# Preparing at the stage borders of a five-layer tower: constants made earlier, two experts layers' weights loaded earlier, and unread products that no longer wait

### What does this kernel compute?

```python
x = s4_tokens(x)                                 # (8, 256, 256): 2048 tokens of 256 numbers, no norm
# gated layer, with residual; xn = layernorm(x)
xc, z = split(xn @ W_in, 2)                      # 512 each
xc = layernorm(silu(causal_conv(xc, 4 taps)), ln_gamma, ln_beta)
xp = xc @ W_xproj                                # 33 columns
delta = clip(softplus(xp[..., :1]), 1e-6, 10);   Bm, Cm = xp[..., 1:17], xp[..., 17:]
A = -clip(softplus(A_param), 0.1, 10)            # (512, 16)
decay = clip(exp(delta[..., None] * A), 1e-6, 1)
y = xc * einsum("bsn,bsin->bsi", Bm * Cm, decay) + xc * D
x = x + (y * silu(z)) @ W_out
# experts 0, with residual: each token goes to one of 8 experts, 256 -> 1024 -> 256, gelu (tanh)
# attention, with residual: 16 heads of 16, causal, rotary, in batches of 256 tokens
# experts 1, with residual: 8 experts with a capacity of 256 tokens, second choice, and a ninth, shared one
```

### What was edited?

1. The gated layer's small inputs are loaded and prepared in s4a: A, the scaled `w_x` (`gwx`) and its two row sums (`c1c0`). The softplus of A is taken by GpSimd and ScalarE.
2. `row_stats` is gone. VectorE takes the statistics of four tiles, then batches 0 and 1's front, then the other twelve tiles (`between`), then batch 0's back.
3. gateb is merged into gatec. The two halves of the partitions are exchanged by products with `ident` on TensorE and not by four transfers, and delta is calculated before the other columns.
4. The first weights of experts 0 (8 of 1,028 KB) are loaded from the last two tiles of gatec on, over `big`, which also holds A's row and half of the exponents.
5. In attention, ScalarE's queue loads the layer's weights, the first load of `h` has two tiles and not four, and four of the nine second weights of experts 1 are loaded behind the first weights; working buffers of attention lie in the place of the other five.
6. In both experts layers the unread products ahead of the first block no longer wait for the stored rows, and are 10 and not 14.

```diff
# pipelined3
     front(1, 1, 0)
+    between()
     back(0, 0, 0)
     with eng.Fori(0, (items - 2) // 2) as i:
         three(2 * i, 0, i)
...
# s4_kernel
+                    a_param, w_x, conv_w, gamma_col, beta_col, a_neg = gate_sources
+                    sp.dma_start(ap_[:], a_param).then_inc(gate_small, 16)
+                    sp.dma_start(wx[:], w_x.rearrange("(c p) n -> p c n", p=P)).then_inc(gate_small, 16)
+                    sp.dma_start(taps[:], conv_w.rearrange("(c p) o k -> p c (o k)", p=P)).then_inc(gate_small, 16)
+                    sp.dma_start(gb[:, 0, :], gamma_col).then_inc(gate_small, 16)
+                    sp.dma_start(gb[:, 1, :], beta_col).then_inc(gate_small, 16)
+                    sp.wait_ge(a_made, 1)
+                    sp.dma_start(a_neg.rearrange("(p c) -> p c", p=P), ap_[:]).then_inc(a_stored, 16)
+                    act.wait_ge(a_steps, 2)
+                    nc.scalar.activation(t1[:], t1[:], ACT.Exp).then_inc(a_steps, 1)
+                    act.wait_ge(a_steps, 3)
+                    nc.scalar.activation(t1[:], t1[:], ACT.Ln, bias=1.0).then_inc(a_steps, 1)
+                    act.wait_ge(gate_small, 80)
+                    for m in range(IC):
+                        nc.scalar.activation(gwx[:, m], wx[:, m], ACT.Copy, scale=gb[:, 0, m:m + 1]).then_inc(gate_loaded, 1)
+                    act.wait_ge(sums_made, 1)
+                    nc.scalar.copy(c1c0[:], r_ps[:, :, 0:XP]).then_inc(gate_loaded, 1)
...
+                    pool.wait_ge(masked, 5)
+                    pool.wait_ge(gate_small, 80)
+                    nc.gpsimd.tensor_scalar(t1[:], ap_[:], 0.0, -2.0, op0=ALU.max, op1=ALU.mult).then_inc(a_steps, 1)
+                    for k in range(2):
+                        nc.gpsimd.tensor_copy(gbs[:, k], spread(gb[:, k, :], 2, P)).then_inc(gb_spread, 1)
+                    nc.gpsimd.tensor_scalar(top[:], ap_[:], 0.0, None, op0=ALU.max).then_inc(gb_spread, 1)
+                    pool.wait_ge(a_steps, 1)
+                    nc.gpsimd.tensor_tensor(t1[:], t1[:], ap_[:], ALU.add).then_inc(a_steps, 1)
...
+                    pool.wait_ge(gb_spread, 3)
+                    pool.wait_ge(a_steps, 4)
+                    nc.gpsimd.tensor_tensor(ap_[:], top[:], t1[:], ALU.add).then_inc(gb_spread, 1)
+                    pool.wait_ge(gb_spread, 4)
+                    nc.gpsimd.tensor_scalar(ap_[:], ap_[:], 0.1, 10.0, op0=ALU.max, op1=ALU.min).then_inc(gb_spread, 1)
+                    pool.wait_ge(gb_spread, 5)
+                    nc.gpsimd.tensor_scalar(ap_[:], ap_[:], -1.0, None, op0=ALU.mult).then_inc(a_made, 1)
+                    pe.wait_ge(gate_small, 80)
+                    pe.wait_ge(gb_spread, 2)
+                    for k in range(2):
+                        for m in range(IC):
+                            last = nc.tensor.matmul(r_ps[:, k, 0:XP], gbs[:, k, m], wx[:, m], start=m == 0, stop=m == IC - 1)
+                    last.then_inc(sums_made, 1)
...
# gated_layer
-        ab = sb("ab", [P, NA * DI])
+        ab = big[:, 0:NA * DI]
+        e_first = big[:, NE * WIDE - NA * DI:].rearrange("p (n i) -> p n i", i=DI)
-            xcf = sb("xcf", [P, 2, IC, SEQ])
+            xcf = big[:, NE * WIDE - 2 * IC * SEQ:].rearrange("p (k m s) -> p k m s", k=2, m=IC)
-            mean, rstd = row_stats(nc, ctx2, "ln0", h)
+            rows_six, (r_sum, r_diff, r_var, r_root, mean, rstd), var_ready, root_ready = stats_tables(nc, ctx2, "ln0")
+            PARTS = (slice(0, 2 * TPB), slice(2 * TPB, NT))
...
-                    sp.wait_ge(a_made, 1)
...
-                    pool.wait_ge(small_loaded, 80)
-                    for k in range(2):
-                        nc.gpsimd.tensor_copy(gbs[:, k], spread(gb[:, k, :], 2, P)).then_inc(ones_made, 1)
-                    act.wait_ge(small_loaded, 80)
-                    nc.scalar.activation(t1[:], ap_[:], ACT.Abs).then_inc(a_steps, 1)
...
-                    nc.scalar.activation(t1[:], t1[:], ACT.Exp, scale=-1.0).then_inc(a_steps, 1)
...
-                    nc.scalar.activation(t1[:], t1[:], ACT.Ln, bias=1.0).then_inc(a_steps, 1)
+                    def root(n):
+                        act.wait_ge(var_ready, n + 1)
+                        nc.scalar.activation(r_root[:, PARTS[n]], r_var[:, PARTS[n]], ACT.Sqrt).then_inc(root_ready, 1)
+                    root(0)
...
-                    dve.wait_ge(a_steps, 3)
-                    dve.wait_ge(small_loaded, 80)
-                    v.scalar_tensor_tensor(ap_[:], ap_[:], 0.0, t1[:], op0=ALU.max, op1=ALU.add).then_inc(chain, one())
...
-                    for m in range(IC):
-                        v.tensor_scalar(gwx[:, m], wx[:, m], gb[:, 0, m:m + 1], None, op0=ALU.mult).then_inc(wx_made, 1)
-                    dve.wait_ge(sums_made, 1)
-                    v.tensor_copy(c1c0[:], r_ps[:, :, 0:XP]).then_inc(wx_made, 1)
-                    dve.wait_ge(wx_made, IC + 1)
-                    dve.wait_ge(ones_made, 3)
+                    def settled():
+                        dve.wait_ge(chain, total())
+                    def variance(n):
+                        s = PARTS[n]
+                        for t in range(s.start, s.stop):
+                            v.bn_stats(rows_six[:, t], h[:, t]).then_inc(chain, one())
...
+                        v.tensor_tensor(r_var[:, s], rows_six[:, s, 2], rows_six[:, s, 5], ALU.add).then_inc(chain, one())
...
+                        v.tensor_scalar(mean[:, s], r_sum[:, s], 0.5, None, op0=ALU.mult).then_inc(chain, one())
...
+                        v.tensor_tensor(r_var[:, s], r_var[:, s], r_diff[:, s], ALU.add).then_inc(var_ready, 1)
+                    def scale(n):
+                        s = PARTS[n]
+                        dve.wait_ge(root_ready, n + 1)
+                        v.reciprocal(rstd[:, s], r_root[:, s]).then_inc(chain, one())
...
+                        v.tensor_tensor(rstd[:, s], rstd[:, s], r_sum[:, s], ALU.mult).then_inc(chain, one())
...
+                    variance(0)
+                    scale(0)
+                    dve.wait_ge(cleared, 2)
...
-                    pipelined3(dve, NB, front, back, late)
+                    def rest():
+                        variance(1)
+                        scale(1)
+                    pipelined3(dve, NB, front, back, late, between=rest)
...
-                    pe.wait_ge(small_loaded, 80)
-                    pe.wait_ge(ones_made, 5)
-                    for k in range(2):
...
-                    last.then_inc(sums_made, 1)
-                    pe.wait_ge(wx_made, IC + 1)
...
-                @block.sync
-                def _(sp):
-                    sp.wait_ge(own_half, 2)
-                    for k in range(2):
-                        to, of = slice(k * H, (k + 1) * H), slice((1 - k) * H, (2 - k) * H)
-                        sp.dma_start(bc[to, 1].rearrange("p t n -> p (t n)"),
-                                     bc[of, 0].rearrange("p t n -> p (t n)")).then_inc(swapped, 16)
-                        sp.dma_start(delta[to, 1], delta[of, 0]).then_inc(swapped, 16)
-                    sp.wait_ge(swapped, 64)
...
-            yt = sb("yt", [P, IC, P])
+            later = e[1].rearrange("p n i -> p (n i)")
+            yt = y[:].rearrange("p k d -> p (k d)").rearrange("p (m n) -> p m n", n=P)
+            swap_ps = ps("swap_ps", [P, 512])
...
+                    sp.wait_ge(arg_ready, upto(NT - 1, NCH))
+                    for e_no in range(NE // 2):
+                        sp.dma_start(next_w1_all[:, e_no], next_w1[e_no]).then_inc(next_w1_loaded, 16)
+                    sp.wait_ge(e_ready, upto(NT - 1, NCH))
+                    sp.wait_ge(sum_done, upto(NT - 2))
+                    for e_no in range(NE // 2, NE):
+                        sp.dma_start(next_w1_all[:, e_no], next_w1[e_no]).then_inc(next_w1_loaded, 16)
...
+                    def settled():
+                        dve.wait_ge(chain, total())
-                    dve.wait_ge(made, 1)
+                    stats_finish(nc, dve, inner, DI, chain, one, total)
+                    dve.wait_ge(gate_loaded, IC + 1)
+                    def facts(cols):
+                        n = cols.stop - cols.start
+                        c1, c0 = spread(c1c0[:, 0, cols], 1, NT), spread(c1c0[:, 1, cols], 1, NT)
+                        v.tensor_tensor(xq[:, :, cols], c1, spread(in_mean[:], 2, n), ALU.mult).then_inc(chain, one())
...
+                        v.tensor_tensor(xp[:, :, cols], raw[:, :, cols], xq[:, :, cols], ALU.subtract).then_inc(chain, one())
...
+                        v.tensor_tensor(xp[:, :, cols], xp[:, :, cols], spread(in_rstd[:], 2, n), ALU.mult).then_inc(chain, one())
...
+                        v.tensor_tensor(xp[:, :, cols], xp[:, :, cols], c0, ALU.add).then_inc(chain, one())
...
+                    facts(slice(0, 1))
+                    v.tensor_scalar(sp1, xp[:, :, 0], -1.0, None, op0=ALU.mult).then_inc(chain, one())
...
```

(150 more changed lines are left out.)

91 lines of the change are left out of this document (21 added, 70 removed).

### Where does the old version spend its time?

One profiled execution on the slowest core, in us unless ns is written; L12 is line 12 of the kernel. 1 busy time (PEld: TensorE's weight loads), 2 busy tenths in 40 slices (PEclk: granted clock), 3 DMA queues, 4 the chain that ended last, 5 costly groups with the idle time before them and its releaser, 6 DMA issues. The chain is left out here.

```text
span 1188.6 us, 21067 instructions
## 1 busy us (share of the span) xinstructions
PE 953.2 (80%) x7840; PEld 699.2 (59%) x7840; DVE 639.0 (54%) x1202; ACT 447.9 (38%) x791; POOL 185.4 (16%) x265
## 2 busy tenths in 40 slices
PE   1039749882999997699999488889899764999997
PEld 1039746651444444499999345555555443999996
DVE  6976435666999995334433254444444345433331
ACT  1026414335888883133333123333333330333331
POOL 1500000000000000122222312222222101222221
PEclk9569969895999999699999799999999986999999
DMA  1000060000111015511111460000000037011110
GB/s 45 0 1 1 0 227 1 0 0 5 37 36 71 35 71 206 239 37 36 33 30 25 140 288 1 1 1 0 0 0 0 2 154 294 28 32 34 37 34 3
DMA packets 18976, 64.89 MB, mean 55 GB/s; under 512 B 6141, under 2 KB 10495, under 8 KB 13920
## 3 DMA queue, kind: packets, MB, share of 16 engines
q1 hardware_dynamic: 14112, 49.31, 11.0%
q0 software_dynamic: 4512, 10.46, 3.1%
q10 hardware_dynamic: 288, 4.26, 0.8%
HBM read 55.39 MB, written 10.45 MB: 55 GB/s over the span
## 5 line engine op out<-in xcount | busy, mean ns | idle before, releaser
L984 PE MATMUL gatec_s_ps<-gatec_e,gatec_diag 64*64 64x512 f32 x1024 | 119.1, 604 | 22.2 <-DVE gatec_diag L896 22.2
L947 ACT ACTIVATE gatec_e<-gatec_e 128x2048 f32<-128x2048 f32 x64 | 120.1, 1908 | 23.9 <-DVE gatec_e L888 23.4
L1427 ACT ACTIVATE moe1c_hid<-moe1c_h_ps,moe1c_wa 128x128 f32<-128x128 f32 x192 | 54.8, 368 | 141.3 <-PE moe1c_h_ps L1518 141.3
L1427 ACT ACTIVATE moe0c_hid<-moe0c_h_ps,moe0c_wa 128x128 f32<-128x128 f32 x184 | 52.5, 368 | 131.1 <-PE moe0c_h_ps L1518 131.1
L454 PE MATMUL s4b_prod<-s4b_vd,s4b_cw 128*64 128x64 f32 x1024 | 60.6, 226 | 50.2 <-DVE s4b_cw L419 50.2
L1518 PEld LDWEIGHTS moe1c_h_ps<-moe1c_xt,moe1c_wa 128*128 128x128 f32 x768 | 91.0, 195 | 2.8 <-issue 1.6
L1518 PE MATMUL moe1c_h_ps<-moe1c_xt,moe1c_wa 128*128 128x128 f32 x768 | 91.4, 278 | 1.2 <-DVE moe1c_xt L1372 1.2
L454 PEld LDWEIGHTS s4b_prod<-s4b_vd,s4b_cw 128*64 128x64 f32 x1024 | 60.4, 141 | 50.5 <-ACT s4b_vd L430 50.5
L1763 DVE TENSOR_REDUCE attn_qk<-attn_s_ps 128x4 f32<-128x512 f32 x64 | 58.4, 955 | 58.8 <-PE attn_s_ps L1947 58.8
L1518 PEld LDWEIGHTS moe0c_h_ps<-moe0c_xt,moe0c_wa 128*128 128x128 f32 x736 | 87.3, 195 | 2.7 <-issue 1.6
L1518 PE MATMUL moe0c_h_ps<-moe0c_xt,moe0c_wa 128*128 128x128 f32 x736 | 87.7, 278 | 1.2 <-DVE moe0c_xt L1372 1.2
(11 more groups left out here) (433 smaller groups left out, 1608.0 us busy)
## 6 DMA issues: line engine op xcount, KB each, us to landing
tower_w_all<-f_w SPq DMA_DIRECT2D x9, 1028.0 KB, 16.8
moe_w_all<-f_w SPq DMA_DIRECT2D x9, 1024.0 KB, 22.7
moe_w_all<-f_w SPq DMA_DIRECT2D x8, 1028.0 KB, 13.1
room<-f_w SPq DMA_DIRECT2D x8, 1024.0 KB, 4.8
rows<-tower_h ACTq DMA_DIRECT2D x2, 2080.0 KB, 12.6
gate_ab<-a_neg SPq DMA_DIRECT2D x1, 4096.0 KB, 12.3
tower_h<-h_mid SPq DMA_DIRECT2D x1, 1536.0 KB, 10.6
moe_b_all<-f_b SPq DMA_DIRECT2D x1, 1152.0 KB, 6.9
```

What stands on the lines that cost most here:

```text
L947: nc.scalar.activation(part, part, ACT.Exp).then_inc(e_ready, 1)
L984: last = mm(s_ps[par][to, r, cols], lhs[of], rhs[of, cols], start=start, stop=stop)
L1427: nc.scalar.activation(hid[:, par, m], h_ps[par][:, m], gelu, bias=wa[:, par, DC * FF + m:DC * FF + m + 1]).then_inc(hid_ready, 1)
```

### How fast was the old version?

| | |
|---|---|
| median of 3 runs | 1186.83 us (1186.06 to 1189.88) |
| the profiled execution | 1190.7 us, span 1188.6 us |
| busy in the span | PE 953.2, DVE 639.0, ACT 447.9, POOL 185.4 us |
| granted clock, mean | 0.918 |
| 150 to 175 us (opening of the gated layer) | PE 11.05 us busy, clock 0.58, DMA share 0.74 |
| 265 to 285 us (factors of the sums) | PE 4.87 us busy, clock 0.54 |
| 330 to 500 us (sums, and routing of experts 0) | PE 149.91 us busy, clock 0.93, DMA share 0.30 |
| 660 to 690 us (opening of attention) | PE 13.17 us busy, clock 0.66, DMA share 0.64 |

### What was expected?

In the stretches touched, setup and not arithmetic was taken to come last. Savings of 8 + 7.5 + 7 + 1.5 + 3 = 27 us, against up to 1 us of cost, gave 1160 us, between 1149 and 1170 us.

### What happened to the run time?

Run time stayed within half a per cent, up by 0.45%.

| | before | after |
|---|---|---|
| median of 8 runs each | 1187.76 us | 1193.69 us |
| range | 1185.66 to 1190.98 | 1191.17 to 1196.44 |
| ratio to before | | 1.0045 (95%: 1.0026 to 1.0064) |
| span of the profiled execution | 1188.6 us | 1194.7 us |
| granted clock, mean | 0.918 | 0.926 |

A forecast was written before the change was run, and what follows sets the result against it.

The forecast's parts named there:

- attention's opening: Attention's start: half as large first token load and weights through another queue, ahead of a 14.00 us wait, save 1.5 us.
- opening of the gated layer: Gated layer's start: preparation moved a stage earlier and norm of four tiles first; net 8 us saved.
- start of the sums: Between the gated layer's halves: a block border and four transfers go; TensorE's sums begin about 7.5 us earlier.
- experts 0, further: First experts layer: weights loaded at the end of the sums, so gathers start when indices are ready; 7 us saved.
- attention's steps: Attention's inner loops: said to be untouched, with no term in the sum.
- experts 1: Second experts layer: four of nine loads gone, so a gather of 6.19 us on the chain takes 3 us less.
- The first projection: Gated layer's opening: starts 15 us earlier than 167.41, with w_in the last thing awaited.
- the second root: Gated layer: VectorE's first convolution must wait for it behind the second batch's copies, giving part back; net 8 us.
- Up to 1 us: Stage before the gated layer: added products and activations cost up to 1 us, as its VectorE chain sets the pace.
- The risk named as strongest: From 330 to 500 us: clock falling from 0.93 to about 0.75 adds over 30 us, about 1191 us; slower: chance 0.01.

### Why was the prediction wrong?

The prediction was 1160 us (1149 to 1170), faster by 27 us, with a chance of 0.01 for slower; measured were 1193.69 us against 1187.76 us.

**The main cause.** The step that failed is the one on attention's opening. It said that a half as large first load of tokens, and the layer's weights through another queue, would save 1.5 us of a wait of 14.00 us. It counted what the tokens gain by going first, and put what the moved loads lose by running beside the bulk at nothing, without a reason. The tokens did gain: their first statistic came 3.6 us after the block's start and not 8.2 us. But before, the projection weights, output weights and rotary table went out first on SyncE's queue, and each had landed under 5 us after its issue. After, they go out on ScalarE's queue while SyncE's issues 13 MB of experts' weights, and the last of the three lands 25.1 us after its issue. The first norm starts 29.9 us after the block's start, not 11.7 us: 18 us lost, more than the 16.9 us that the kernel had gained up to there. With those three loads put back on SyncE's queue and the whole rest of the change kept, the kernel took 1171.13 us. With the move alone on the kernel before it took 1211.48 us against 1188.37 us.

A second part of the miss is smaller: with the loads put back the kernel was 17.2 us faster than before, and not 27 us. Where the rest stayed is told under "the other steps".

**Why 32 KB took so long.** The table is loaded as 512 pieces of 64 bytes (128 partitions, two functions, two tiles), the output weights as 256 pieces of 1 KB. The profile's packet counts fit: ScalarE's queue has 1,360 packets, and 832 with the table alone put back on SyncE's queue, a difference of 528, that is 512 pieces and one packet more for each of the 16 engines. In the kernel after, the projection weights landed at 654.25 + 14.5 = 668.8 (issue and time to landing), the output weights at 657.68 + 16.4 = 674.1 and the table at 683.4. So the output weights' 256 pieces took 5.3 us and the table's 512 took 9.3 us; if they are spread evenly over the 16 engines, that is 0.33 us for a piece of 1 KB and 0.29 us for a piece of 64 bytes. With the move alone on the kernel before, the same two steps took 5.4 and 9.4 us. A piece costs about the same whether it has 64 bytes or 1 KB. The nine loads beside them are of 1,028 KB, about 8 KB for a partition; at the 418 GB/s of that stretch, a sixteenth of it for each engine, 8 KB take about 0.31 us (an estimate from these rows). So the engines seem to take turns between the two queues by number of pieces, whatever their size: each small piece costs the time of one big one. With the table alone put back on SyncE's queue the kernel took 1174.93 us, and with all three left on ScalarE's queue but the experts' weights issued only after they had landed 1174.54 us, the table landing in 6.7 us. The taking of turns itself is inferred from these durations; that the company of the big transfers makes the delay, and not the queue, is shown.

The windows view of the kernel after, over the wait, shows the compute engines idle and the transfers at over 410 GB/s (columns: stretch, length, PE, PEld, DVE, ACT, POOL, clock, DMA share, GB/s):

```profile
660.00:670.00 10.00, 0.00 (x0) 0.00 (x0) 0.82 (x5) 0.31 (x2) 0.32 (x2) 0.50 1.04 418
670.00:680.00 10.00, 0.00 (x0) 0.00 (x0) 0.00 (x0) 0.00 (x0) 0.00 (x0) 0.50 1.03 415
```

The Trainium skill, "DMA: Bandwidth & Descriptors", section "Queues, rings and completion order", says that each DMA engine takes turns between the queues that have work, and drains a whole packet, typically of 9 to 17 descriptors, before it switches. The trace fits this: by an estimate from that page, with packets of 16 pieces on either side, the output weights are one turn behind 16 x 0.31 = 5 us of bulk, and the table two turns, 10 us; measured were 5.3 and 9.3 us. Turns of one piece each would fit these numbers as well, and no run here tells the two apart.

**The other steps**, from the traces of before and of the kernel with the three loads put back, where they can be seen undisturbed. The third column compares the same event in both, and "less" takes off what had been gained or lost ahead of it. The events are the first convolution, the first product of the sums, experts 0's first second product, attention's first norm, the start of experts 1's block, and the end. These two executions differ by 14.5 us, the medians by 17.2 us:

| step | forecast | measured |
|---|---|---|
| opening of the gated layer, first convolution | 8 us earlier | 8.2 us (174.1 to 165.9) |
| start of the sums, further | 7.5 us | 2.5 us (292.97 to 282.3, less 8.2) |
| experts 0, further | 7 us | 6.4 us (504.6 to 487.5, less 10.7) |
| opening of attention, without the moved loads | 1.5 us | 2.4 us (682.3 to 662.8, less 17.1) |
| attention's steps | 0 | 5.1 us lost (966.9 to 952.5 is 14.4, less 19.5) |
| experts 1 | 3 us | 0.1 us (span 1188.6 to 1174.1 is 14.5, less 14.4) |

- The first projection came 15.3 us earlier (167.41 to 152.09), where 15 us were forecast. That the second root would give back part of it was right: it ran at 164.84, and the convolution followed at 166.19.
- The border between the gated layer's halves brought 6.9 us: from the last statistic of the projections to the first sum it was 14.6 us after (267.95 to 282.53) and 21.5 us before (271.45 to 292.97). But part of the lead was gone ahead of it, in the projections, where TensorE's clock was lower: between 176 and 206 us it was granted at 0.84 in the kernel after, and at 1.00 in the kernel before. With the experts' weights held back in attention (the same code up to there) the clock was 0.95 and then 1.00 between 176 and 236 us, and the sums started at 276.5 and not at 282.3. So 6 us here hang on how the clock fell in one execution. But it fell low in three of the four profiled executions that have the new opening (0.84 in each) and in neither of the two with the old one (1.00 in both), so it may be a price of the denser opening. No run here settles that.
- Attention's steps lost 5 us in one execution, and most of it between the first and the last masked product (252.4 and 248.5 us), at a clock of 0.83 in their first 30 us against 1.00. With the table alone put back it was 0.94, and from the first to the last masked product it took 248.2 us.
- In experts 1 the first gather was shorter by 2.8 us with the loads put back (3.4 and not 6.2 us), about as forecast. It was lost on both sides of it. Ahead of it, from the block's start to the gather, it was 30.9 us and not 29.2 us: TensorE's clock in the first 5 us was 0.70 and not 1.00. Behind it, from the first norm to the first second product, it was 12.7 us and not 11.6 us. In the kernel after, TensorE's first 32 products there took 6.29 us and not 5.41 us. In experts 0 the same stretch grew from 11.6 us to 12.6 us. The unread products are 10 and not 14 there; whether their number is the reason wasn't tried.
- Nor is it shown that the four loads that are gone made the gather short. With the move alone on the kernel before, all nine loads were there and the gather took 3.1 us: it was issued 32.4 us after the block's start, and from 1022 to 1025 us the transfers' share was down to 0.30. In the kernel before it was issued 29.2 us after the start, and from 996 to 999 us that share was 1.00. So the gather is short when it comes behind the last of the bulk, by fewer loads or by a later start.
- "Up to 1 us" for the products in the stage before fits: the gated layer's statistics began at 145.53 and not at 144.85, 0.7 us later in this execution.

**The risk named as strongest**, a lower clock over a long stretch that would have brought 1191 us, gives nearly the measured time but not its cause: from 330 to 500 us, the stretch it named, the clock was 0.93 after as before. That the two times are close is chance.

### What carries over to other kernels?

- A load that the next stage waits for belongs ahead of the bulk transfers on the same queue. On a second queue it shares the engines with the bulk, and lands late: for the table 4.5 us from issue to landing became 25.1 us. If it must be on another queue, hold the bulk until it has landed (1174.54 us against 1193.69 us).
- Ask what each wait really needs. Here the first norm and the first products waited for all three loads by one count, though neither reads the table. A count for each load might have hidden part of the delay; that wasn't tried.
- Beside a bulk transfer on another queue, price a load by its number of pieces, not by its bytes: here 32 KB in 512 pieces of 64 bytes took 9.3 us, and 256 KB in 256 pieces of 1 KB took 5.3 us.
- When a change shortens several borders, forecast for each moved transfer what else is in flight when it runs, and undo single moves before the whole is judged: here one move of three lines hid a gain of 1.45%.

### What did the runs show of the hardware that was not expected?

- Pieces of 64 bytes and of 1 KB alike took about 0.3 us each on their engine, on average, beside pieces of about 8 KB from the other queue.
- The first issue on ScalarE's queue took 3.40 us beside the bulk, 3.31 us beside the tokens alone, and 2.44 and 3.97 us in two other runs; on SyncE's queue, as the block's first transfer, the same load was issued in 0.38 us.
- The same code was granted another clock in its middle from execution to execution: 0.84 and 0.95 in the same 30 us, with the next stage starting at 282.3 and 276.5 us. In the kernel with the three loads put back, 4 runs lie between 1165.43 and 1175.88 us, a spread of 0.9%, where the 8 of the kernel before spread 0.4%.
